# Ternary weight sums in other buffers and an earlier stage, weight loads issued by ScalarE, write-backs by GpSimd

### What is the reference?

```python
def ffn(x, w):                       # weight 2048 x 2048
    alpha = max(mean(abs(w)), 1e-8)
    w_q = clip(round(w / alpha), -1, 1)
    beta = max(max(abs(x), axis=-1, keepdims=True) / 127, 1e-8)
    x_q = clip(round(x / beta), -127, 127)
    return (x_q @ w_q.T) * alpha * beta

def attn(x):                         # 16 heads of 128
    q, k, v = (x @ Wq.T) * 128**-0.5, x @ Wk.T, x @ Wv.T
    g = log_sigmoid(x @ Wg.T)
    # per head: S = S * exp(g) + k v^T;  y = q S
    return layernorm(y, gamma, beta) @ Wo.T

x = x + 0.5 * ffn(layernorm(x), w)   # x: 16 x 2048 x 2048, float32
x = x + attn(layernorm(x))
x = x + 0.5 * ffn(layernorm(x), w)
```

### Which lines change?

The ternary sums get two buffers of their own choice, each for one half of the columns: one over `Asb`, one over `qt` and what follows it. The sums of q = 0 are made between the evictions of slab 0's output projection, those of q = 1 in the first eight groups of its second feed-forward; loads and stores of them are issued by GpSimd at other places. `Asb` is cleared again before the heads of slab 1. In the heads ScalarE issues those loads of weights that are not cast and whose ring buffer did not hold a unit to be written back (`beside_heads`). The write-backs of the heads of slabs 1 and 2 are issued by GpSimd, after a wait for the cast.

```diff
+    def beside_heads(n):
+        (kind, g), b = units[n]
+        return kind == "H" and b >= 3 and not is_cast(n) and not is_kept(ring_before(n))
...
-        heads8 = nc.alloc_sbuf_tensor_at("heads8", [128, 16384], F8, offset=qp_at)
+        tern8 = [nc.alloc_sbuf_tensor_at(f"tern{i}", [128, 8192], F8, offset=at) for i, at in enumerate((asb_at, qt_at))]
...
+        def by_pool(n):
+            return units[n][0][0] == "H" and units[n][0][1] > 0
...
+        SUMS = (2, 4, 6, 8, 10, 12, 14, 15)
...
-            if kind == "A" and g == FIRST + 1:
-                e.wait_ge(*TW[0].of("all"))
...
         # SyncE
-                if (g, h) == (FIRST, 0):
-                    e.wait_ge(*TW[1].of("all"))
...
-                    if not is_cast(n) and not is_kept(n):
+                    if not is_cast(n) and not is_kept(n) and not beside_heads(n):
...
-                    if n > 0 and is_kept(n - 1) and held(n - 1):
+                    if n > 0 and is_kept(n - 1) and held(n - 1) and not by_pool(n - 1):
                         write_back(n - 1)
...
         # GpSimd
+            def tern_back(q, half):
+                cs = slice(half * 2048, (half + 1) * 2048)
+                for i in range(2):
+                    e.dma_start(out=tern8[half][:, i * 4096:(i + 1) * 4096].rearrange("p (c w) -> p c w", c=2),
+                                in_=s_f[q + 2 * i].rearrange("p (c w) -> p c w", c=2)[:, :, cs]
+                                ).then_inc(*(TL[half].up(q, by=16) if i else TL[half].up(by=16)))
+            def tern_out(q, half):
+                e.wait_ge(*VD.of("T4", q, half))
+                e.dma_start(out=s_t[q].rearrange("p (c w) -> p c w", c=4)[:, :, half * 2048:(half + 1) * 2048],
+                            in_=tern8[half][:].rearrange("p (c w) -> p c w", c=4)).then_inc(*TW[half].up(q, by=16))
             for b in range(4):
+                if b == 1:
+                    for n in range(4):
+                        e.wait_ge(*WB[place(n)].of(n))
+                    e.wait_ge(*TD.of("Y", 0, 3, 3))
+                    for half in range(2):
+                        tern_back(0, half)
                 cast(unit_of[("P4", 0), b])
             for g in range(2, NSL + 1):
                 if g < NSL:
                     e.wait_ge(*TD.of("Y", g - 2, 3, 3))
                     if g == 2:
+                        for half in range(2):
+                            tern_out(0, half)
...
                     if g == FIRST + 1:
-                        for n in range(4):
-                            e.wait_ge(*WB[place(n)].of(n))
-                        for t in range(TPS):
-                            e.wait_ge(*XT[t].of("C", g - 2))
-                        for q in range(2):
-                            if q == 1:
-                                e.wait_ge(*VD.of("ahead", g))
-                            e.dma_start(out=tern(q)[:, 0:8192], in_=s_f[q]).then_inc(*TL[q].up(by=16))
-                            e.dma_start(out=tern(q)[:, 8192:16384], in_=s_f[q + 2]).then_inc(*TL[q].up("all", by=16))
-                        for q in range(2):
-                            e.wait_ge(*VD.of("T4", q))
-                            e.dma_start(out=s_t[q], in_=tern(q)).then_inc(*TW[q].up("all", by=16))
+                        for half in range(2):
+                            e.wait_ge(*TW[half].of(0))
+                            tern_back(1, half)
+                        for half in range(2):
+                            tern_out(1, half)
...
                 for h in range(H):
+                    n = unit_of[("H", g - 1), h]
                     if late(h) >= g - 1:
-                        cast(unit_of[("H", g - 1), h])
+                        cast(n)
+                    if is_kept(n):
+                        e.wait_ge(*RC[place(n)].of(n))
+                        e.dma_start(out=s_h[h], in_=buf(n)[:, 0:NB * 384]).then_inc(*WP[place(n)].up(n, by=16))
...
         # VectorE, heads(g)
+                if g == FIRST:
+                    for half in range(2):
+                        e.wait_ge(*TW[half].of(1))
+                    e.memset(Asb[:], 0.0).then_inc(*VD.up())
+                    e.wait_ge(*VD.own())
...
         # VectorE, output(g), after the group's extremes
+                    if g + 1 == FIRST and k in SUMS:
+                        ternary_sum(0, SUMS.index(k) % 4, SUMS.index(k) // 4)
...
-                if g + 1 == FIRST and k is not None and 3 <= k <= 10:
-                    ternary_sum(1, (k - 3) // 2, (k - 3) % 2)
+                if g + 1 == FIRST and k is not None and 0 <= k <= 7:
+                    ternary_sum(1, k % 4, k // 4)
...
-                    if g + 1 == FIRST:
-                        for i in range(8):
-                            ternary_sum(0, i // 2, i % 2)
                     ffn2(("P5", g), co["C"], lambda k, g=g: beside(g, k))
...
         # ScalarE, heads(g)
+                if g == FIRST:
+                    e.wait_ge(*TW[1].of(1))
                 for h in range(H):
                     e.wait_ge(*TD.of("proj", g, h, 0))
+                    if 1 <= h <= H - 3 and beside_heads(unit_of[("H", g), h + 2]):
+                        n = unit_of[("H", g), h + 2]
+                        e.wait_ge(*TD.of("unit", ring_before(n)))
+                        e.wait_ge(*written(kept_at(n)))
+                        e.dma_start(out=buf(n)[:, 0:NB * 384], in_=s_h[h + 2]).then_inc(*RA[place(n)].up(n, by=16))
```

More of the change, by code:

```diff
@@ L256, in emit @@
         S = [sb(f"S{i}", D, BF16, 2) for i in range(2)]
-        qp_at = top
         qp = sb("qp", 8 * 512, BF16, 2)
         kdT = sb("kdT", 8 * 512, BF16, 2)
+        asb_at = top
         Asb = sb("Asb", 8 * 512, BF16, 2)
         kt = [sb(f"kt{i}", 1024, BF16, 2) for i in range(2)]
+        qt_at = top
         qt = sb("qt", 768, BF16, 2)
@@ L336, in emit @@
         RL = [count(f"unit_in{i}") for i in range(3)]
+        RA = [count(f"unit_in_beside{i}") for i in range(3)]
         RC = [count(f"unit_cast{i}") for i in range(7)]
         WB = [count(f"unit_out{i}") for i in range(7)]
+        WP = [count(f"unit_out_pool{i}") for i in range(3)]
         OD = [count(f"out_done{i}") for i in range(6)]
@@ L379, in operand @@
                     "S1": summed(0), "S2": summed(1), "S4": summed(2)}[OPERAND[m]][:, :, cs]
-        def tern(q):
-            return nb[:].bitcast(F8) if q == 0 else heads8[:]
         def bank(phase, k):
@@ L391, in emptied, with written @@
             return (SD if on_act else VD).of("ev", phase, k)
+        def by_pool(n):
+            return units[n][0][0] == "H" and units[n][0][1] > 0
+        def written(n):
+            return (WP if by_pool(n) else WB)[place(n)].of(n)
         def place(n):
@@ L400, in landed @@
         def landed(n):
-            return (RC if is_cast(n) else RL)[place(n)].of(n)
+            return (RC if is_cast(n) else RA if beside_heads(n) else RL)[place(n)].of(n)
         def step_before(g, hg, t):
@@ L555, in _ @@
                         if is_kept(before):
-                            e.wait_ge(*WB[place(before)].of(before))
-                        e.wait_ge(*WB[place(kept)].of(kept))
+                            e.wait_ge(*written(before))
+                        e.wait_ge(*written(kept))
                         if not seven((kind, g)):
@@ L560, in _ @@
                         elif b % 2 == 0:
-                            e.wait_ge(*TW[b // 2].of("all"))
+                            for half in range(2):
+                                e.wait_ge(*TW[half].of(b // 2))
                             e.dma_start(out=buf(n)[:, 0:8192], in_=s_f[b // 2]).then_inc(*RL[place(n)].up(by=16))
@@ L971, in ternary_sum @@
                 name = ("T1", "T3", "T2", "T4")[i]
-                b11, b21, b12, b22 = (tern(q)[:, c * 4096 + half * 2048:c * 4096 + half * 2048 + 2048] for c in range(4))
+                b11, b21, b12, b22 = (tern8[half][:, c * 2048:(c + 1) * 2048] for c in range(4))
                 if i == 0:
-                    e.wait_ge(*TL[q].of("all"))
+                    e.wait_ge(*TL[half].of(q))
                 out, a, b = {"T1": (b11, b12, b11), "T3": (b12, b22, b12), "T2": (b22, b22, b11),
@@ L977, in ternary_sum @@
                 e.wait_ge(*VD.own())
-                e.tensor_tensor(out, a, b, ALU.subtract, saturate=False).then_inc(*VD.up(name, q))
+                e.tensor_tensor(out, a, b, ALU.subtract, saturate=False).then_inc(*VD.up(name, q, half))
             def moments(kind, src, t, b):
```

### What did one profiled run look like?

How to read it: one execution, slowest core, us unless ns; L and a number is a source line. 1 busy time by engine, 2 the same in 40 slices (tenths; PEclk the granted TensorE clock), 3 DMA queues, 4 the chain that set the end, 5 groups by cost and what they waited for, 6 DMA issues and landing times.

```text
span 3348.2 us, 48234 instructions; the slowest of 8 cores (3310.2 to 3348.2 us)
## 1 busy us (share of the span) xinstructions
PE 3190.1 (95%) x16994; PEld 1526.2 (46%) x16994; DVE 2221.4 (66%) x3998; ACT 770.5 (23%) x1482; POOL 52.7 (2%) x102
## 2 busy tenths in 40 slices
PE   1989999897999999999999999999999999999998
PEld 1434544343444454444544454444544445444544
DVE  6637666665884678747776578856788477736655
ACT  5412311022310223112231122202231122312210
POOL 0000000000000000000000000000000000000000
PEclk9999999998999999999999999999999999999999
DMA  9899769699777788676586766766686755755444
GB/s 279 183 219 197 162 147 264 217 208 160 194 208 209 201 218 209 182 219 184 159 226 177 217 173 186 216 188 194 175 218 188 217 166 165 214 154 160 134 155 141
DMA packets 346267, 643.02 MB, mean 192 GB/s; under 512 B 277568, under 2 KB 277600, under 8 KB 303792
## 3 DMA queue, kind: packets, MB, share of 16 engines
q1 hardware_dynamic: 332576, 546.36, 55.3%
q0 software_dynamic: 13456, 93.58, 16.5%
HBM read 573.82 MB, written 83.89 MB: 196 GB/s over the span
## 4 chain that ended last, share of the span: by engine, by line
PE 80%; DMA 7%; DVE 6%; ACT 3%; SPq 3%; issue 2%; another core or an unknown queue 0%; DVEq 0%; ACTq 0%; POOL 0%; POOLq 0%
PE pj L831 36%; PE pj L702 29%; PE pj L754 9%; PE pT L754 3%; ACT xT L1439 2%; DMA ring<-wh 2%; DMA xT<-vy 2%; SPq L493 1%; SPq L482 1%; DMA fw<-fw 1%; PE pA L784 1%; PE pP L805 1%; DMA kdT<-kd 1%; PE pY L815 1%; PE pY L818 1%
## 5 line engine op out<-in xcount | busy, mean ns | idle before, releaser
L831 PE MATMUL pj<-xT,ring 128*128 128x512 bf16 x6144 | 1370.5, 381 | 25.2 <-DMA ring<-wh 24.6
L702 PE MATMUL pj<-ring,xT 128*128 128x512 bf16 (+1 forms) x4864 | 1062.5, 380 | 24.4 <-DVE ost L1299 10.5
L831 PEld LDWEIGHTS pj<-xT,ring 128*128 128x128 bf16 x6144 | 591.1, 98 | 708.9 <-issue 38.9
L702 PEld LDWEIGHTS pj<-ring,xT 128*128 128x128 bf16 (+1 forms) x4864 | 474.9, 98 | 595.5 <-issue 34.5
L1024 DVE TENSOR_TENSOR_SCAN Cs<-rest_s,lsg 128x512 f32<-128x512 bf16 x128 | 156.7, 1224 | 325.2 <-ACT lsg L1403 325.2
L754 PE MATMUL pj<-ring,xT 128*128 128x512 fp8e4 x1152 | 263.3, 379 | 0.0
L1400 ACT ACTIVATE lsg<-pj 128x512 f32<-128x512 f32 x128 | 76.4, 597 | 711.5 <-PE pj L831 705.3
L754 PE MATMUL pj<-ring,nb 128*128 128x512 fp8e4 x864 | 198.2, 379 | 0.6 <-DVE ost L1196 0.6
L1393 ACT CAST vy<-pY 128x512 bf16<-128x512 f32 x128 | 74.9, 585 | 433.8 <-PE pY L818 408.8
L754 PEld LDWEIGHTS pj<-ring,xT 128*128 128x128 f16 x1152 | 111.7, 98 | 131.5
L1439 ACT ACTIVATE xT<-xT,bet,gam 128x128 bf16<-128x128 bf16 x384 | 149.2, 479 | 64.0 <-DMA xT<-vy 63.8
(11 more groups left out here) (168 smaller groups left out, 2742.5 us busy)
## 6 DMA issues: line engine op xcount, KB each, us to landing
ring<-s_h SPq DMA_DIRECT2D x102, 1536.0 KB, 8.3
ring<-s_v SPq DMA_DIRECT2D x28, 2048.0 KB, 8.5
ring<-s_o SPq DMA_DIRECT2D x28, 2048.0 KB, 9.4
ring<-s_t SPq DMA_DIRECT2D x48, 1024.0 KB, 7.2
ring<-wh POOLq DMA_DIRECT2D x26, 1536.0 KB, 19.8
ring<-s_f SPq DMA_DIRECT2D x36, 1024.0 KB, 5.1
s_h<-ring SPq DMA_DIRECT2D x16, 1536.0 KB, 19.5
out<-ost SPq DMA_DIRECT2D x92, 256.0 KB, 6.2
```

Of the source, the lines that this page charges most:

```text
L702: return e.matmul(bank(phase, k), xt[:, ic * SLAB + t * 128:ic * SLAB + (t + 1) * 128], buf(n)[:, ic * 512:(ic + 1) * 512], start=ic == 0, ...
L831: mm = e.matmul(bank(phase, 3 * h + j), buf(n)[:, ic * 384 + j * 128:ic * 384 + (j + 1) * 128], xt[:, ic * SLAB:(ic + 1) * SLAB], start=ic ...
```

### What were the times without the change?

| what | value |
|---|---|
| time, median of 3 runs | 3353.3 us (3347.7 to 3363.2) |
| the profiled execution, its own time | 3349.75 us |
| its span, core 7, the slowest | 3348.2 us |
| spans of cores 0 to 7 | 3327.5, 3334.2, 3343.0, 3321.8, 3319.0, 3310.2, 3315.6, 3348.2 us |
| TensorE matmuls busy | 3190.1 us, 95% of the span |
| VectorE busy | 2221.4 us, 66% |
| ScalarE busy | 770.5 us, 23% |
| GpSimd busy | 52.7 us, 2% |
| bytes moved | 643.02 MB, mean 192 GB/s |
| mean granted TensorE clock, core 7 | 0.990 |
| TensorE's wait for the turned keys, cores 2 and 7 | 18.5 us each |

### What was expected?

TensorE was taken to bound the kernel; -10.5 (eviction wait) - 5 (clock) - 9 (key wait) - 3 (clock) + 5 (output stage) = -22.5 us from 3353.3 gave about 3331 us, range 3308 to 3354.

### Did it help?

New time over old: 1.0157, so slower.

| | before | changed |
|---|---|---|
| comparable executions | 3347.7, 3353.3, 3363.2 us | 3379.5, 3400.6, 3416.6 us |
| profiled execution | 3349.75 us | 3379.5 us |
| slowest core, span | core 7, 3348.2 us | core 2, 3378.0 us |
| fastest core, span | 3310.2 us | 3317.6 us |

The changed kernel is slower: its ratio to before is 1.0157 (95% interval 1.0106 to 1.0207). The profiled execution is the fastest of its three, so its trace shows the smaller part of the loss.

What follows compares the result with a forecast made beforehand.

Steps and rivals of the forecast that it cites:

- the 18.5 us are queueing ... I count half: -9 us, and -3 us of the clock: Second slab's heads: key transposes queue behind SyncE's loads and write-back; half the 18.5 us wait goes, -9 us, clock -3 us.
- TensorE's wait of 10.5 us for an eviction before the second feed-forward goes, and 5 us of lost clock with it: Before the second feed-forward: moving the sums into the output stage removes the eviction wait, -10.5 us, and returns clock, -5 us.
- The output stage takes +5 us, as the moved sums crowd VectorE and the DMA engines there: Output stage: VectorE needs 59.1 of 55 us and the sums' stores join the last weight casts; +5 us for both.
- TensorE's waits for cast weights stay, 0: Mostly first slab's heads: the 24.6 us of waits for cast weights remain, 0.
- The way to the other side: Sums and stores delay output stage some 15 us; GpSimd's write-back frees buffers 10.4 us late, key wait stays: 3365 us.
- TensorE's idle time after its start at some 75 us, nearly all before 830 us: Whole kernel: TensorE idles only some 75 us, so gains are possible only around first ternary sums and second slab's heads.

### Why was the prediction wrong?

It forecast 3331 us and a gain, and gave a loss a chance of 0.08; the change made the kernel slower, by a ratio of 1.0157 (1.0106 to 1.0207). One step failed, and it turned the sign.

**The main cause.** ScalarE's weight loads run on a second DMA queue beside SyncE's transposes of the keys, and the transposes then land late. In the slabs in which some heads are still cast by GpSimd's DMAs this makes stalls of TensorE, which occur by chance without those loads too, longer and more frequent: in the profiled executions the slowest core waited 48.7 us for turned keys instead of 18.5 us, and six of eight cores waited over 5 us instead of two. With ScalarE's loads and the moved sums, but the write-backs put back, the ratio was 1.0148 (1.0039 to 1.0257); with the loads put back on SyncE and the rest kept it was 0.9997 (0.9921 to 1.0072). With the loads on ScalarE's queue but at the moments at which SyncE used to issue them, one execution took 3428.5 us against 3341.4 to 3365.3 of the kernel before, and the mean span, over the cores with a clock of 0.98 or more in all executions, was 3351.4 us (20 cores) against 3326.6 (48).

**The failed step: "the 18.5 us are queueing ... I count half: -9 us, and -3 us of the clock".** I took TensorE's wait of 18.5 us for the turned keys for one behind other entries of SyncE's queue, so that fewer entries would shorten it. What was short was not issue time (a load's issue took about 0.5 us of that queue) but service by the shared DMA engines. The trace of the kernel before already showed it. On core 2, where the wait of 18.5 us ended at 776.9 us, SyncE's queue stood so (start, duration of the issue):

```profile
750.74 1.19 SPq L504 DMA_TRANSPOSE kdT<-kd  x1
752.04 24.20 SPq L493 DMA_TRANSPOSE xT<-nb  x1
```

The key transpose that TensorE waited for was issued at 750.7 us in 1.2 us and landed 25.8 us later; the last load before it had been issued at 738.8 us and landed 12.0 us after that, when this transpose was issued. On core 7 the awaited transpose stood right behind a load whose issue took 0.45 us, and landed 24.0 us after its own. Taking loads out of the queue could give either wait no more than such an issue time. The prediction even held the clue, as it said that the bytes stay and that the DMA share was 1.02. In place of -12 us stood +30 us (48.7 less 18.5) on the slowest core, and the clock from 660 to 860 us, in the heads of slab 1, fell from 0.95 before to 0.88.

The general notes of the Trainium skill ("Trainium Kernel Development and Optimization", section "Key Constraints") say that DMAs issued from several engines share 16 DMA engines and interleave, and that issuing from several engines saves only the issue time. The runs here agree: a load's issue took about 0.5 us of SyncE's queue, and that saving was less than the harm. The Trainium skill's page "DMA: Bandwidth & Descriptors", section "Queues, rings and completion order", says that each DMA engine takes its queues in turn, a packet at a time. The queues carry very different packets here. From 765 to 850 us on the slowest core, q1 (SyncE's, only transposes) and q10 (ScalarE's, only loads) stood so (packets, MB, share of 16 engines):

```profile
q1 hardware_dynamic: 6198, 1.54, 53.5%
...
q10 hardware_dynamic: 288, 3.15, 23.8%
```

Half of the engines' time went to small packets of 1.54 MB in all. From 700 to 760 us, before the stall, the same queue on the same core needed far less for more; and in the 65.4 us stall of the kernel with the sums alone (740 to 815 us, core 0), where nothing was on q10, it needed more still:

```profile
q1 hardware_dynamic: 7002, 1.73, 15.8%
...
q1 hardware_dynamic: 4541, 1.29, 79.2%
```

Worked out from these rows, as an estimate, a small packet takes 0.02 us of an engine's time before the stall, 0.12 us in it, and 0.21 us in the stall without ScalarE's loads. So the collapse does not need the second hardware queue; with loads there the stalls are more frequent. That the transposes lose turns to the large packets is not shown, as no run here looked at single packets.

**TensorE's wait of 10.5 us for an eviction before the second feed-forward goes, and 5 us of lost clock with it: right.** TensorE no longer waits for this eviction, and the stretch from 588 to 657 us went from 58.5 us of matmuls at a clock of 0.90 to 69 us at 1.00.

**The output stage takes +5 us, as the moved sums crowd VectorE and the DMA engines there: right in kind, a little small.** On the slowest core waits of 4.6 us (evictions), 1.8 us (a sum) and 0.7 us (a weight cast) stand there, 7.1 us, with the clock at 0.95 from 470 to 535 us. Another core waits 5.9 us for the value weights and 1.1 us for the cast.

**TensorE's waits for cast weights stay, 0: about right.** On the slowest core they were 24.6 us before and 18.3 us after.

**The way to the other side: the right place, the wrong mechanism.** I named write-backs by GpSimd that free a buffer too late. With the sums and those write-backs alone no loss was measured (0.9997, 0.9921 to 1.0072), and TensorE waited nowhere over 0.2 us for a stored weight unit in slabs 1 and 2.

**What I did not look at.** Before, two of eight cores had the key wait and six had none, which suggests chance per core. With the sums alone, seven cores took 3301.6 to 3324.6 us and one, with a single stall of 65.4 us, 3378.1. A change in the odds shows on every core's mean and more on the slowest of eight: with the sums and ScalarE's loads, the cores with a clock of 0.98 or more took 3360.1 us in the mean, against 3320.6 with the sums alone, and 15 of 24 took over 3345 us, against 4 of 60. The prediction also put TensorE's idle time after its start at some 75 us, nearly all before 830 us; the trace has 87 us from 120 us on, 60 of them before 830.

What stays open: why the engines' throughput collapses in a stall (49 to 90 GB/s at a share of about 1), why loads on a second queue bring it on more often, and how much the moved sums gain. The ratio of the sums alone, 0.9979, has an interval from 0.9880 to 1.0078, wider than the effect. Core by core they look like a gain of some 5 us: the cores with a clock of 0.98 or more took 3320.6 us in the mean with the sums alone and 3319.4 us with GpSimd's write-backs as well, against 3325.8 before. The slowest core of an execution does not show that.

### What carries over to other kernels?

Moving DMA issues from a crowded queue to an idle engine removed only the issue time here, about 0.5 us a load. First see whether the queue's entries are slow to issue or slow to be served: look up when the awaited transfer was issued and when it landed. Where it is service, the moved transfers may delay what stayed, as they did the small-packet transposes here. Where a wait shows on some cores and not on others, count it over all cores before giving it a size, as the slowest core is the metric. Take changes with separate parts apart early: here GpSimd's write-backs were harmless, the moved sums removed their wait as planned, and ScalarE's loads lost more than both could give.

### What did the runs show of the hardware?

- Key transposes of 128x512 bf16 landed in 2.4 us at the median of slabs 3 to 7 and at the worst in 11.4 to 17.3 us per core, as long as large loads shared their queue (three kernels). With the same loads on a second queue the median stayed at 2.4 to 2.8 us and the worst rose to 16.2 to 35.2 us (five kernels): almost only the tail moves.
- A DMA share of about 1 does not mean throughput. In the stalls it stood beside 49, 63 and 90 GB/s, and a share of 1.06 beside 210 GB/s some 20 us before one of them. In two of the stalls a packet of the transposes' queue took 0.12 and 0.21 us, against 0.02 us before the first (estimates from the packets and shares above).
- TensorE standing still for 20 us at a time showed a granted clock of 0.50 (1.2 of 2.4 GHz). After the 48.7 us stall the first 10 us, which hold its last moment, were at 0.78, and the next 20 us at 1.00.
